# Both attentions begin with the first images; the other half's transposes and v move into the loop, and one set of statistics serves two norms in a row

## The diff under test

The first attention's second norm is no longer computed from the output of the first. The mean and variance of the mixer's result x give both: xa = (x - mean) / sqrt(var + eps), and xb = (x - mean) / sqrt(var (1 + eps) + eps eps), whose scale comes from the same power instruction and whose result ScalarE writes with a bias of -mean times the scale. Before the first iteration only the first half of xT is made, with three pairs of q and k and v of the first two images. The other half's 8 transposes come at the end of iteration 2, v of the third image at the end of iteration 3, of the fourth after iteration 5; xT's second half is evacuated there by ScalarE and VectorE. The first scores are issued before the third pair of q and k. In the second attention the last expert's seventh output tile comes after the first half's transposes and the eighth after two pairs of q and k, and VectorE norms the last two tiles after the first maximum. VectorE evacuates v with its bias in the first attention, ScalarE all of it in the second.

```diff
...
@@ -52,7 +52,10 @@
 GROUPS = NB * HT
-V_BANK = 7, 4, 5, 6
+EPS_MIX, EPS_FFN = 1e-5, 1e-5
+V_BANK = 5, 6, 1, 1
+V_TURN = {3: 2, 5: 3}
+SECOND = 2
...
@@ -264,10 +269,7 @@
-            if n in (2, 3):
-                return 2 * NQT + q // 2 * NQT + (n - 2) * (NQT // 2) + q % 2
-            return n * NQT + q
+            return (n if n < 3 else n - 1) * NQT + q
...
@@ -419,7 +419,8 @@
                 two = slice(2 * q, 2 * q + 2)
-                pool.tensor_tensor(rstd[:, two], vare[:, two], neghalf[:, two], ALU.pow).then_inc(s_ln_rstd, 1)
+                sets = slice(0, 2 if n == 2 else 1)
+                pool.tensor_tensor(rstd[:, sets, two], vare[:, sets, two], neghalf[:, sets, two], ALU.pow).then_inc(s_ln_rstd, 1)
...
@@ -445,9 +446,7 @@
             ln_rstds(1)
-            for qs in halves:
-                ln_rstds(2, qs)
-                ln_rstds(3, qs)
+            ln_rstds(2)
...
@@ -642,7 +641,7 @@
                     act.copy(vaug[:, 2 * q:2 * q + 2, :, 0:HD],
-                             ps[:, V_BANK[q], 0:2 * C].rearrange("p (a h e) -> p a h e", a=2, h=HEADS)).then_inc(s_vaug_a, 1)
+                             ps[:, V_BANK[q], 0:2 * C].rearrange("p (a h e) -> p a h e", a=2, h=HEADS)).then_inc(s_vaug, 1)
...
@@ -659,11 +658,15 @@
                 first, end = st * GROUPS, (st + 1) * GROUPS
-                for c in range(first, first + HT):
-                    pair(c, 4 + c - first)
-                if st == 1:
-                    values(2)
-                    values(3)
+                pair(first, 4)
+                pair(first + 1, 5)
+                pair(first + 2, 4)
+                if st == 0:
+                    for t in range(NT // 2, NT):
+                        twice_normed(t)
+                else:
+                    values(0)
+                    values(1)
                 for c in range(first, end):
...
@@ -673,12 +676,22 @@
                     context(c)
+                    if c - first == SECOND:
+                        evac_T(1 + 3 * st, None if st else col_ln1, parts=[2], second=1)
+                    if st == 1 and c - first in V_TURN:
+                        values(V_TURN[c - first])
             def gelus_begin():
                 act.wait_ge(s_mw, 11 * 16)
                 mlp_gelu(0, range(2))
-            evac_T(1, col_ln1)
+            def twice_normed(t):
+                act.wait_ge(s_shift, t // 2 + 1)
+                act.activation(xb[:, t, :], xres[:, t, :], ACT.Identity, bias=shift[:, t:t + 1], scale=rstd[:, 1, t:t + 1]).then_inc(s_xb, 1)
+            for t in range(NT // 2):
+                twice_normed(t)
+            evac_T(1, col_ln1, parts=range(2))
             attention(0, lambda: evac_T(2, parts=range(2)), gelus_begin)
...
@@ -690,7 +703,7 @@
                 mlp_gelu(1 + e)
-            evac_T(4)
+            evac_T(4, parts=range(2))
             attention(1, lambda: evac_T(5, parts=range(2)), lambda: None)
...
@@ -717,12 +730,15 @@
                 dve.wait_ge(s_ln_mv, 2 * norm_turn(n, q) + 2)
-                dve.tensor_scalar(vare[:, 2 * q:2 * q + 2], mv[:, 2 * q:2 * q + 2, 1], eps, None, ALU.add).then_inc(s_ln_var, 1)
+                if n == 2:
+                    dve.tensor_scalar(vare[:, 1, 2 * q:2 * q + 2], mv[:, 2 * q:2 * q + 2, 1], 1.0 + EPS_FFN, EPS_MIX * EPS_FFN,
+                                      ALU.mult, ALU.add)
+                dve.tensor_scalar(vare[:, 0, 2 * q:2 * q + 2], mv[:, 2 * q:2 * q + 2, 1], eps, None, ALU.add).then_inc(s_ln_var, 1)
             def norm_out(n, q, src, dst):
                 dve.wait_ge(s_ln_rstd, norm_turn(n, q) + 1)
                 for t in (2 * q, 2 * q + 1):
-                    dve.tensor_scalar(dst(t), src(t), mv[:, t, 0:1], rstd[:, t:t + 1], ALU.subtract, ALU.mult).then_inc(s_ln_out, 1)
+                    dve.tensor_scalar(dst(t), src(t), mv[:, t, 0:1], rstd[:, 0, t:t + 1], ALU.subtract, ALU.mult).then_inc(s_ln_out, 1)
...
@@ -849,12 +865,22 @@
-            for qs in halves:
-                layernorm(2, tiles(xres), tiles(xa), 1e-5, add_mixer, qs)
-                layernorm(3, tiles(xa), tiles(xb), 1e-5, lambda q: dve.wait_ge(s_ln_out, 2 * norm_turn(2, q) + 2), qs)
-            evac_T(1, col_ln1)
-            def attention(st, src, dst, normed=None):
+            def shift_pair(q):
+                dve.wait_ge(s_ln_rstd, norm_turn(2, q) + 1)
+                two = slice(2 * q, 2 * q + 2)
+                dve.scalar_tensor_tensor(shift[:, two], mv[:, two, 0], -1.0, rstd[:, 1, two], ALU.mult, ALU.mult).then_inc(s_shift, 1)
+            for q in range(NQT):
+                add_mixer(q)
+                norm_stats(2, q, tiles(xres), EPS_MIX)
+                if q:
+                    shift_pair(q - 1)
+                    norm_out(2, q - 1, tiles(xres), tiles(xa))
+            shift_pair(NQT - 1)
+            norm_out(2, NQT - 1, tiles(xres), tiles(xa))
+            def attention(st, src, dst, normed=None, late=None):
...
@@ -862,13 +888,10 @@
                     dve.wait_ge(s_v, 4 * st + q + 1)
-                    to = vaug[:, 2 * q:2 * q + 2, :, 0:HD]
-                    made = ps[:, V_BANK[q], 0:2 * C].rearrange("p (a h e) -> p a h e", a=2, h=HEADS)
-                    if st == 0:
-                        bias = vb[:].rearrange("p (o h e) -> p o h e", o=1, h=HEADS).broadcast_to([P, 2, HEADS, HD])
-                        dve.tensor_tensor(to, made, bias, ALU.add).then_inc(s_vaug_v, 1)
-                    else:
-                        dve.tensor_copy(to, made).then_inc(s_vaug_v, 1)
+                    bias = vb[:].rearrange("p (o h e) -> p o h e", o=1, h=HEADS).broadcast_to([P, 2, HEADS, HD])
+                    dve.tensor_tensor(vaug[:, 2 * q:2 * q + 2, :, 0:HD],
+                                      ps[:, V_BANK[q], 0:2 * C].rearrange("p (a h e) -> p a h e", a=2, h=HEADS), bias,
+                                      ALU.add).then_inc(s_vaug, 1)
...
@@ -899,13 +922,13 @@
                 first, end = st * GROUPS, (st + 1) * GROUPS
-                values(0)
-                values(1)
                 maximum(first)
                 less_maximum(first)
                 if st == 0:
-                    values(2)
-                    values(3)
+                    values(0)
+                    values(1)
+                else:
+                    late()
                 maximum(first + 1)
...
@@ -914,6 +937,10 @@
                         less_maximum(c + 2)
+                    if c - first == SECOND:
+                        evac_T(1 + 3 * st, None if st else col_ln1, bank=2)
+                    if st == 0 and c - first in V_TURN:
+                        values(V_TURN[c - first])
                     if c % HT == 1 and c - HT > first:
...
@@ -998,9 +1025,19 @@
-            layernorm(5, tiles(xres), tiles(xb), 1e-6, last_expert)
-            evac_T(4)
-            attention(1, xres, xend, xb)
+            for q in range(NQT - 1):
+                last_expert(q)
+                norm_stats(5, q, tiles(xres), 1e-6)
+                if q:
+                    norm_out(5, q - 1, tiles(xres), tiles(xb))
+            norm_out(5, NQT - 2, tiles(xres), tiles(xb))
+            last_expert(NQT - 1)
+            def last_norm():
+                norm_stats(5, NQT - 1, tiles(xres), 1e-6)
+                norm_out(5, NQT - 1, tiles(xres), tiles(xb))
+            attention(1, xres, xend, xb, last_norm)
             evac_T(5)
...
@@ -1273,6 +1310,10 @@
                         pe.wait_ge(s_attn, c // HT - 1)
+                    if c - first == SECOND + 3:
+                        xT_ready(1 + 3 * st, 1)
+                    if c - first - 3 in V_TURN:
+                        pe.wait_ge(s_vaug, 4 * st + V_TURN[c - first - 3] + 1)
                     for q in range(2):
...
@@ -1292,8 +1333,8 @@
                     if c == first:
-                        pe.wait_ge(s_vaug_v, 6 if st else 4)
-                        up_to(pe, s_vaug_a, 2 * st)
+                        pe.wait_ge(s_vaug, 4 * st + 2)
+                        read_out(3)
                     else:
...
@@ -1333,18 +1374,14 @@
                 pair(first + 1, 5)
-                second_half()
-                pair(first + 2, 6)
+                outputs_end()
+                scores(first)
+                pair(first + 2, 4)
+                pe.wait_ge(s_qk, 2 * (first + 2))
                 token_values(0)
-                pe.wait_ge(s_qk, 2 * (first + 1))
+                fold(first)
+                read_out(2)
                 token_values(1)
-                xT_ready(1 + 3 * st, 1)
-                scores(first)
-                pe.wait_ge(s_qk, 2 * (first + 2))
-                token_values(2)
-                fold(first)
-                pe.wait_ge(s_qk, 2 * (first + 3))
-                token_values(3)
                 scores(first + 1)
...
@@ -1362,6 +1399,10 @@
                         fold(c + 2)
+                    if c - first == SECOND:
+                        second_half()
+                    if c - first in V_TURN:
```

(33 more changed lines are left out.)

## What the kernel has to compute

```python
x = x + scan_mixer(_ln_c(x))                 # eps 1e-6
t = _ln_t(x)                                 # eps 1e-5: (x - mean) / sqrt(var + eps)
h = _ln(t, ln1_g, ln1_b)                     # eps 1e-5: a norm of a norm
q, k, v = split(h @ in_w.T + in_b)           # 12 heads of 16, softmax over 256 keys
t2 = t + softmax(q @ k.T / 4) @ v @ out_w.T + out_b
t2 = t2 + gelu(t2 @ mlp_w1 + mlp_b1) @ mlp_w2 + mlp_b2
xm = _ln(t2, ln2_g, ln2_b)                   # top 2 of 4 experts, gated sum
x = x + t2 + moe(xm)
x = x + attention(_ln_c(x))                  # eps 1e-6, 12 heads, no bias in q, k, v
x = x + routed_experts(_ln_t(x))             # 16 experts, argmax
```

## The kernel as it stood

| What | Value |
|---|---|
| median of 3 runs | 734.43 us (733.21 to 735.98) |
| profiled execution, own time | 734.89 us |
| its span | 733.1 us |
| granted TensorE clock, mean | 0.957 |
| PE busy | 632.4 us (86%) |
| DVE busy | 440.3 us (60%) |
| ACT busy | 249.2 us (34%) |
| POOL busy | 220.6 us (30%) |
| chain that ended last, by engine | PE 57%, DVE 25%, issue 8%, ACT 6%, POOL 2% |

### One profiled run, no edit

The page is one execution under the profiler, slowest core; times in us unless marked ns, Lnnn a source line. Parts: engine busy times, 40 slices in busy tenths (PEclk is TensorE's granted clock), DMA queues, the critical chain, the costliest instruction groups (busy, mean ns, idle before and its releaser), DMA issues.

```text
span 733.1 us, 9572 instructions
## 1 busy us (share of the span) xinstructions
PE 632.4 (86%) x3573; PEld 399.3 (54%) x3574; DVE 440.3 (60%) x736; ACT 249.2 (34%) x342; POOL 220.6 (30%) x164
## 2 busy tenths in 40 slices
PE   5987987887877877899889979999999899789996
PEld 2351322222222366566547749486678566579985
DVE  4489999998999685777732421010125578752453
ACT  2555544453433111345442240303122455420110
POOL 2106976966966523011100000000000011114254
PEclk9996999998999998999999998999999999997998
DMA  6020010110100005000029700110000000002453
GB/s 203 1 51 18 16 47 4 30 33 7 44 15 0 1 6 192 1 1 2 1 90 274 260 1 1 64 65 0 1 1 0 1 2 1 2 1 76 125 156 102
DMA packets 18183, 34.73 MB, mean 47 GB/s; under 512 B 4328, under 2 KB 12670, under 8 KB 17838
## 3 DMA queue, kind: packets, MB, share of 16 engines
q1 hardware_dynamic: 16526, 30.34, 14.0%
q0 software_dynamic: 1616, 3.84, 1.5%
HBM read 25.61 MB, written 8.37 MB: 46 GB/s over the span
## 4 chain that ended last, share of the span: by engine, by line
PE 57%; DVE 25%; issue 8%; ACT 6%; POOL 2%; DMA 0%; DVEq 0%; ACTq 0%; POOLq 0%
PE ps L1397 11%; DVE hst L812 8%; PE ps L1378 7%; DVE ps L808 6%; PE ps L1265 5%; PE ps L1381 4%; PE ps L1109 3%; DVE nmx L876 3%; PE ps L1302 3%; PE ps L1323 2%; PE ps L1313 2%; ACT pT L658 2%; PE ps L1521 2%; PE ps L1540 2%; PE ps L1198 2%
## 5 line engine op out<-in xcount | busy, mean ns | idle before, releaser
L435 POOL TENSOR_TENSOR hC<-hst,Crep 128x1024 f32<-128x1024 f32 x48 | 113.3, 2363 | 73.4 <-DVE hst L812 69.1
L812 DVE TENSOR_TENSOR_SCAN hst<-dA,ps 128x512 f32<-128x512 f32 x96 | 117.2, 1221 | 7.3 <-ACT dA L589 1.5
L1198 PE MATMUL ps<-hC,gsum 128*96 128x512 f32 x192 | 101.4, 614 | 1.5 <-POOL hC L435 1.5
L422 POOL TENSOR_TENSOR rstd<-vare,neghalf 128x2 f32<-128x2 f32 x28 | 20.1, 719 | 220.3 <-DVE vare L720 220.3
L589 ACT ACTIVATE dA<-ps,negA 128x1020 f32<-128x1020 f32 x48 | 53.2, 1109 | 91.7 <-PE ps L1181 82.4
L628 ACT ACTIVATE hid<-ps,hb 128x512 f32<-128x512 f32 x60 | 36.7, 686 | 109.2 <-PE ps L1381 109.2
L990 DVE SCALAR_TENSOR_TENSOR xres<-ps,comb,xres 128x192 f32<-128x192 f32 x32 | 11.9, 413 | 100.7 <-PE ps L1397 100.7
L808 DVE TENSOR_TENSOR ps<-ps,Brep 128x512 f32<-128x512 f32 x96 | 64.9, 676 | 4.6 <-PE ps L1192 4.5
L1397 PE MATMUL ps<-ew,hid 128*128 128x192 f32 x384 | 66.2, 336 | 0.6 <-DVE xres L983 0.6
L1397 PEld LDWEIGHTS ps<-ew,hid 128*128 128x128 f32 x384 | 64.8, 197 | 3.4 <-ACT hid L628 2.3
L1192 PE MATMUL ps<-u_stk,sel 96*128 96x512 bf16 x96 | 38.8, 406 | 32.1 <-DVE hst L812 32.1
(11 more groups left out here) (225 smaller groups left out, 946.8 us busy)
## 6 DMA issues: line engine op xcount, KB each, us to landing
fw<-in_fw SPq DMA_DIRECT2D x2, 2688.0 KB, 20.1
ew<-in_ew SPq DMA_DIRECT2D x8, 576.0 KB, 4.8
sorted_rows<-in_blank_rows SPq DMA_DIRECT2D x1, 4427.5 KB, 36.2
d_stk<-d_parts SPq DMA_DIRECT2D x36, 64.0 KB, 2.0
u_stk<-u_parts SPq DMA_DIRECT2D x36, 64.0 KB, 2.0
xr<-sorted_rows SPq DMA_DIRECT2D x23, 96.5 KB, 2.1
xs<-sorted_rows SPq DMA_DIRECT2D x23, 96.0 KB, 2.2
w_qk<-in_w_qk SPq DMA_DIRECT2D x2, 768.0 KB, 5.4
```

Source lines behind the costliest of these rows:

```text
L435: pool.tensor_tensor(in_scan_order(hC[:, i % NH], k), as_scanned(hst[:, i % NH], k), as_scanned(Crep[:, k % 2], k), ALU.mult).then_inc(s_h ...
L812: dve.tensor_tensor_scan(hst[:, i % NH, half], dA[:, i % 2, 2 * hf:2 * hf + 2].rearrange("p b t -> p (b t)"), ps[:, 4 + hf, :], 0.0, ALU.m ...
L1198: pe.matmul(ps[0:DI, hf, :], gsum[:, i % NG, :], hC[:, i % NH, hf * HALF:(hf + 1) * HALF], start=False, stop=(i == NBLK - 1), skip_group_c ...
```

## Expected

It took a chain of norms through VectorE to bound the stretch before the first attention, and TensorE the loop iterations. Its terms were 734.4 - 12.4 + 3.2 - 1.8 + 3.2 = 726.6 us; it predicted 726.5 us, range 721.5 to 731.

## On the chip

Change in run time: -1.3%.

The changed kernel takes 725.52 us (median of 7 runs, 722.03 to 730.53) against 734.43 us before (7 runs, 729.53 to 737.57). The ratio is 0.987, with a 95% interval of 0.984 to 0.991: 1.3% faster, some 9 us.

What follows compares the result with a forecast made beforehand.

Steps and rivals of the forecast that it cites:

- a chain through VectorE, norm and norm of the norm: Before the first attention: VectorE norms tiles, norms the result, then the other tiles; said to bound this stretch, ending at 281.95 us.
- The first attention begins 12.4 us earlier: Start of the first attention: first turned scores at about 283 us instead of 295.47, entered in the sum as -12.4 us.
- The engine order that was written down: First attention's start: q and k pairs at 272, scores 276, first maximum by 279, v and second scores, turned scores about 283.
- The first half comes 2 us earlier: Before the first attention: without the second round of statistics, the first half of xT comes about 2 us earlier than 272.50.
- The loop takes 3.2 us back: Each attention's loop: moved transposes and v cost 3.7 us of TensorE, less a few tenths hidden behind ScalarE waits, about 3.2 us.
- The second attention loses 1.5 us: Second attention: its start gains less than 2 us, its loop pays 3.2 us back, so it loses about 1.5 us.
- 1.8 were forecast: Start of the second attention: first turned scores less than 2 us earlier than 569.99 us, entered in the sum as -1.8 us.
- The strongest way to the other side: Both attentions: evacuations delay each maximum, some 2 us more each, and GpSimd's clearing takes most of the first's gain; about 737 us.
- 3.7 us of TensorE's work: Each loop: a half's transposes at 1.04 us and two pieces of v at 1.3 us each, on the engine bounding the iterations.

## Afterwards

### Why the prediction was right

It said 726.5 us; the measured time is 725.5 us.

**The main cause.** In the kernel before, the first scores of the first attention had to come behind all that its beginning made, and TensorE stood there and waited for VectorE to norm the last four tiles twice. From the end of the first two pairs of q and k to the first scores it took 11.5 us before and nothing after. From the first addition of the mixer's result to the first turned scores it took 32.24 us before and 19.53 us after, 12.7 us less, of which the loop takes 4.3 us back. The shared statistics alone take 8.1 of the 12.7 us: the first half of the images is ready 1.7 us earlier, and the waits for the last tiles, 3.0 us, are gone, with a stretch of low clock that stood behind them. The new order adds the other 4.6 us, since the transposes, the third pair and v no longer stand ahead of the first scores. The kernel before with the shared statistics alone takes 726.1 us (ratio 0.989, 0.983 to 0.996), as much as the whole change with its 725.5 us (ratio 0.987, 0.984 to 0.991) as far as these intervals can tell.

**What held the last tiles.** The prediction called it a chain through VectorE, norm and norm of the norm. In the main it was the end of this chain: the last write was held up by GpSimd's clearing of a buffer. With the clearing put later in the kernel before, and nothing of the change, TensorE's waits for these tiles were 0.6 us instead of 3.0, and the first turned scores came 5.15 us earlier, which is most of the 8.1 us of the shared statistics.

**The first attention begins 12.4 us earlier: right.** The engine order that was written down put the first turned scores at about 283 us; they start at 280.00, and the first addition is 2.76 us earlier in that trace, so it is 282.8 on the same scale. The time saved is 12.7 us in the traces, and 12.3 us (19.96 against 32.24) with the second attention put back as before. The prediction did not divide it between the parts, and they overlap. Sharing the statistics alone, with the order of before, gives 8.1 us, the new order alone, with the norms of before, 8.3 us, both 12.7, because either takes the same wait away: sharing has the last tiles ready before they are asked for, and the order asks for them later. With the order alone a piece of the wait remains: the scores for the first maximum were done at 278.94 us, and VectorE was free for it only at 282.02 us, since GpSimd's clearing stretched its last write to 3.26 us.

**The first half comes 2 us earlier: right.** From the first addition to its evacuation it is 268.01 - 260.47 = 7.54 us after and 272.50 - 263.23 = 9.27 us before, 1.7 us less.

**The loop takes 3.2 us back: right in kind, a little high in the first attention.** With the order alone the stretch from its first to its last turned scores grew by 2.71 us, from 69.82 to 72.53. The changed kernel's grew by 4.33 us, and 1.6 of them are in the first iteration, 9.90 us instead of 8.29, where the granted clock was 0.50 from 283.6 to 287.0 us. In the second attention it was 3.3 us: 75.20 against the 71.93 that two kernels with the old order showed where no such stretch fell.

**The second attention loses 1.5 us: right that it gives nothing, the loss is smaller.** Its turned scores came 2.66 us earlier (28.97 against 31.63 us from the last expert's first output), where 1.8 were forecast; less the 3.3 us of its loop that is a loss of 0.6 us. The transposes did wait for VectorE's norm, for 1.76 us. In the two profiled executions the attention as a whole is even 1.0 us shorter, because that of before had 1.6 us of lower clock in its first iteration and that of after had not. The kernel with the new first attention and the old second takes 727.1 us, by its interval (0.981 to 0.992) not to be told from the whole change.

**What the prediction passed over.** It spoke of the write stretched to 3.26 us as part of the chain and did not price what hung on it, nor the clock, which was 0.50 from 280.5 to 287.2 us in the kernel before. With the clearing put behind this write the write took 0.67 us, and of the 5.15 us by which the turned scores came earlier 2.4 are shorter waits and 2.7 matmuls at full clock, the third pair of q and k taking 1.89 us instead of 3.62. So two fifths of the 12.7 us could be had by one wait. Over all runs that kernel's median was only 0.2% shorter (ratio 0.995 to 1.001); 1.6 us were lost again in its trace to a lower clock in the first iteration. In the changed kernel the clash is still there, 3.19 us on the write of xa, but off the path.

**The strongest way to the other side did not happen.** It was said that the evacuations in the loop might cost each attention 2 us more, by making every maximum late. The loops paid 2.7 and 3.3 us in all, against 3.7 us of TensorE's work put into each.

**What stays open.** What brings the low clock in the first iteration. In the first attention it was in both traces that have sharing and order together, but also in the kernel before with the clearing put later, and not in those of the kernel before, of sharing alone and of order alone; in the second attention identical code showed it in some traces and not in others. It was not tried further, and neither was what brought the clock down at 280.45 us in the kernel before. The shares of the parts come from one trace of each kernel. Moving the clearing in the changed kernel was not tried either.

### What to carry to other kernels

Where an engine waits for the second part of its input, first ask whether that input can be ready sooner, and what holds its last piece: here one wait on GpSimd gave 5.2 us at the start without any of the change, the shared statistics alone gave nearly the whole gain, and the reordering, which takes the same wait away from the other end, added 4.6 us at the start and paid 2.7 us of it back inside a loop that TensorE bounds. Two measures against one wait don't add up. Moving work into such a loop gains only where TensorE stood idle before; where it was busy, as in the second attention, it is worth nothing.

### What the runs showed of the hardware

- GpSimd's clearing of vaug holds up a VectorE write until it is over. In the kernel before, the second of a pair of 128x192 writes took 2.79 us and ended at 281.94, just behind the clearing of 128x3072 that ran from 279.18 to 281.84; with the clearing later the whole pair took 0.67 us. A VectorE write to xT whose input is in ps took the same 0.81 us under this clearing (from 279.37, in the run with the clearing later) as in the kernel before, where it came behind the clearing of 128x3072. The Trainium skill, SBUF — State Buffer, section "SBUF: two separate sides", says that GpSimd and a VectorE operation in a two-port mode share a port pair as an exclusive lock, held for the whole instruction by the one that starts first, so that the other blocks. The traces agree that one waits for the other's end; by their start times the write that was held began 0.03 us ahead of the clearing.
- A stretch at half clock can cost as much as the wait beside it. In the kernel before, TensorE was idle for 0.38, 0.39 and 2.27 us ahead of the last transposes, the clock fell 0.7 us into the third of these waits, and from 280.5 to 287.2 us it was 0.50, which is 1.2 GHz; in the run with the clearing later it was 1.00 there, and the same matmuls took 2.7 us less. An idle time of this length alone does not bring it: with the order alone one of 2.45 us was followed by a clock of 1.00. The Trainium skill, TensorE: Matmul & The Clock Gate, Part 1 ("What's actually happening"), says that the gate knows two levels, 1.2 and 2.4 GHz, set by how busy the engine has been; the stretch at 0.50 agrees with the lower level.
- In six traces (the kernel before, the changed one and four variants) with twelve attentions, the first iteration took about 8.3 us in five, 8.64 us in one (the new second attention, where VectorE still norms two tiles) and 9.8 to 9.9 us in six. The mean granted clock over the iteration was 0.83 in these six, 0.50 in a part of it, and 1.00 in the other six. Identical code fell on either side, so a difference of 1.6 us between single traces of this kernel says nothing unless this stretch is looked at.
- The code ahead of the first addition of the mixer's result, the same in all six, took 260.4 us in two traces and 262.7 to 263.3 us in four, with a mean granted clock of 0.97 in the two and 0.94 to 0.95 in the four. This is as much as some of the terms above, and why kernels are compared by stretches above.
- A whole run follows the clock as well: of 13 runs of the kernel before on one chip, the two slowest (738.17 and 737.23 us) had a mean granted clock of 0.956 and 0.957, and the two fastest (730.15 and 730.27 us) 0.964 and 0.967.
